# Five chunks of 32, 64, 64, 64 and 32 steps instead of four of 64, with the second chunk's work packed into the first 32 steps of a recurrence

### Which function is being tuned?

```python
# x: (32, 256, 256), cond: (32, 256); 8 experts of 128, a shared MLP of 512
shared = (silu(x @ sw1.T) * (x @ sw3.T)) @ sw2.T
s = sigmoid(x @ router_w.T + (cond @ router_t_w.T)[:, None])
topk_idx = top_k(s + router_bias, 2)             # gates: s of the two, over their sum
routed = sum_e combine[..., e] * (gelu(x @ rw1[e].T) @ rw2[e].T)
x = x + (shared + routed) / 3
xW = x @ Wx + b
h_t = tanh(h_(t-1) @ Wh + xW_t)                  # 256 steps, h_0 from cond
out = x + h
```

### What was edited?

The lengths become 32, 64, 64, 64 and 32 steps. Chunk 0 has 128 columns and is all float32; its down blocks 4 to 11 run the left half of the output first and then the right one. It is routed in a pass of its own, the other chunks in a second. Chunk 1's units run at a planned rate of 6.5 matmuls per step of the first recurrence steps, with a fourth PSUM bank for its up tiles; 8 of its 12 down blocks and its projection are float32, with no split. Chunk 2 begins at step 27, at three per step. Chunk 4 is made of split parts of 128 columns. The splits of the weights are put in other places, some into the recurrence, and the loads of x lie between those of the weights.

```diff
-STEPS = 64
-CHUNKS = TIME // STEPS
-TOK = STEPS * SEQS
+LENGTHS = [32, 64, 64, 64, 32]
+CHUNKS = len(LENGTHS)
+STARTS = [sum(LENGTHS[:c]) for c in range(CHUNKS + 1)]
+TOK = max(LENGTHS) * SEQS
+FIRST_TOK = LENGTHS[0] * SEQS
...
-LOGIT_OPS, GATE_OPS, ROUTER_OPS = 1, 23, 24
+def tokens(c):
+    return LENGTHS[c] * SEQS
+def x_at(c):
+    return KT * SEQS * STARTS[c]
+def chunk_of(t):
+    return next(c for c in range(CHUNKS) if t < STARTS[c + 1])
+TILES_OF = [tokens(c) // P for c in range(CHUNKS)]
+TILE_AT = [sum(TILES_OF[:c]) for c in range(CHUNKS)]
+ALL_TILES = sum(TILES_OF)
+ROUTE_TILES = [(0, TILES_OF[0]), (TILES_OF[0], ALL_TILES)]
+LATER_TILES = ALL_TILES - TILES_OF[0]
+LOGIT_OPS, ROUTER_OPS = 1, [22, 21]
 UP_BANKS = 3
-UNITS = ("T0 T1 T2 T3 T4 T5 D0 T6 T7 D1 T8 D2 T9 D3 T10 T11 D4 T12 D5 T13 D6 T14 D7 T15 "
-         "D8 D9 D10 D11").split()
+NEXT_BANK = 3
+FIRST_UNITS = ("T0 T1 T2 T3 D0 T4 T5 D1 T6 T7 D2 T8 T9 D3 T10 T11 D4 T12 D5 T13 D6 T14 D7 T15 D8 D9 D10 D11").split()
+LATER_UNITS = ("T0 T1 T2 T3 T4 T5 D0 T6 T7 D1 T8 D2 T9 D3 T10 T11 D4 T12 D5 T13 D6 T14 D7 T15 "
+               "D8 D9 D10 D11").split()
+UNITS = [[], FIRST_UNITS] + [LATER_UNITS] * (CHUNKS - 2)
...
+NEXT_PARTED = range(4, 8)
+NEXT_WHOLE = [b for b in range(BLOCKS) if b not in NEXT_PARTED]
...
-X_AFTER = 4
+X_AFTER = (2, 3, 4, 5)
+WH_AFTER, B_AFTER = 12, 6
...
+INPUT_LAG = [2, 3]
+AHEAD, BEHIND = 6, 4
+WARM_UPS = 7
+def block_mms(c):
+    out = []
+    for unit in UNITS[c]:
+        if c == 1 and unit[0] == "D" and int(unit[1:]) in NEXT_WHOLE:
+            out += [("whole", int(unit[1:]), m, WHOLE_COST) for m in range(KT)]
+        else:
+            out += [(unit[0], int(unit[1:]), n, 1.0) for n in range(UNIT_MMS)]
+    return out
+def input_mms(c):
+    out = [("B", m, 0, 1.0) for m in range(KT)]
+    if c == 1:
+        return out + [("input_whole", k, m, WHOLE_COST) for k in range(KT) for m in range(KT)]
+    return out + [("I", n, 0, 1.0) for n in range(3 * KT * KT)]
...
+WHOLE_COST = 3.7
+RATE, INPUT_RATE = 3, 2
+MORE_STEPS = 0
+DENSE_RATE = 6.5
...
-    c = 1
+    mms = [block_mms(c) for c in range(CHUNKS)]
+    ins = [input_mms(c) for c in range(CHUNKS)]
+    c, room = 1, 0.0
...
-        free = RATE + (t < MORE_STEPS)
+        if len(blocks[1]) < len(mms[1]):
+            room += DENSE_RATE
+        else:
+            room = RATE + (SECOND_FROM <= t < SECOND_FROM + MORE_STEPS)
         for n in range(1, CHUNKS):
-            whole, lagged = len(blocks[n]) == CHUNK_MMS, blocks[n] and blocks[n][-1] + INPUT_LAG <= t
-            if whole and len(inputs[n]) < (BIAS_MMS + INPUT_MMS if lagged else BIAS_MMS):
-                inputs[n] += [t] * INPUT_RATE
-                free -= INPUT_RATE
-        for _ in range(free):
-            if len(blocks[c]) == CHUNK_MMS and c + 1 < CHUNKS:
+            whole = len(blocks[n]) == len(mms[n])
+            lagged = whole and blocks[n][-1] + INPUT_LAG[n > 1] <= t
+            take = INPUT_RATE if whole and len(inputs[n]) < (len(ins[n]) if lagged else BIAS_MMS) else 0
+            for _ in range(take):
+                room -= ins[n][len(inputs[n])][3]
+                inputs[n].append(t)
+        while room >= 0.5:
+            if len(blocks[c]) == len(mms[c]) and c + 1 < CHUNKS:
                 c += 1
-            (blocks[c] if len(blocks[c]) < CHUNK_MMS else idle).append(t)
-    assert all(inputs[n][-1] <= n * STEPS - 3 for n in range(1, CHUNKS))
+            if len(blocks[c]) == len(mms[c]):
+                idle.append(t)
+                room -= 1
+            elif c == 2 and t < SECOND_FROM:
+                break
+            else:
+                room -= mms[c][len(blocks[c])][3]
+                blocks[c].append(t)
...
+SECOND_FROM = 27
...
-    "T0 T1 time_bias logits0 T2 T3 T4 T5 logits1 logits2 logits3 D0 T6 T7 D1 T8 D2 T9 T10 D3 T11 T12 "
-    "turn_gates0 turn_gates1 T13 spread0 T14 spread1 T15 spread2 spread3 D4 D5 D6 D7 start D8 D9 D10 D11 inputs"
+    "T0 T1 time_bias logits0 T2 T3 logits1 T4 T5 logits2 T6 T7 logits3 D0 D1 logits4 T8 T9 T10 turn_gates0 D2 D3 spread "
+    "T11 T12 T13 T14 T15 left4 left5 left6 left7 left8 left9 left10 left11 right4 right5 right6 turn_gates1 right7 "
+    "right8 right9 right10 right11 start inputs"
 ).split()
 FIRST_ACT = (
-    "x0 split0 squash0 split1 squash1 squash2 x1 split2 split3 split4 scores split5 squash3 split6 split7 "
-    "squash4 squash5 bias squash6 wh squash7 wx squash8 squash9 squash10 squash11"
+    "squash0 scores0 split0 squash1 split1 squash2 x1 squash3 scores1 squash4 split2 squash5 squash6 split3 squash7 split4 "
+    "squash8 split5 squash9 bias squash10 split6 squash11 split7 wh split8 split9 wx"
 ).split()
 FIRST_DVE = (
-    "low_x0 low0 half_silu0 low1 product0 cond pick time_bias half_silu1 product1 half_silu2 low_x1 product2 "
-    "low2 low3 low4 route0 route1 route2 low5 route3 route4 route5 route6 route7 half_silu3 route8 route9 route10 "
-    "product3 route11 route12 route13 low6 route14 route15 route16 route17 route18 route19 route20 route21 "
-    "route22 route23 split_gates low7 copy_gates bias wh product4 product5 product6 product7 product8 product9 "
-    "product10 product11 residual0 residual1"
+    "cond pick half_silu0 product0 time_bias first_route0 first_route1 first_route2 first_route3 half_silu1 product1 "
+    "first_route4 first_route5 first_route6 first_route7 half_silu2 product2 first_route8 first_route9 first_route10 "
+    "first_route11 first_route12 half_silu3 product3 first_route13 first_route14 first_route15 first_route16 "
+    "first_route17 first_route18 first_route19 first_route20 first_route21 later_route0 low0 later_route1 split_gates "
+    "later_route2 later_route3 later_route4 low_x1 product4 later_route5 product5 later_route6 later_route7 product6 "
+    "later_route8 product7 later_route9 later_route10 product8 later_route11 product9 later_route12 later_route13 "
+    "product10 later_route14 product11 later_route15 later_route16 later_route17 later_route18 later_route19 "
+    "later_route20 bias copy_gates low1 residual0 wh low2 residual1 low3 low4 low5"
...
+            def down_next(b, m):
+                col = place(f"D{b}") + m * P
+                pe.wait_ge(hs_done, BLOCKS + b + 1)
+                if b == 0 and m == 0:
+                    pe.wait_ge(x1_done, KT)
+                ins = mm(acc[:, m, :], w_raw[:, col:col + P], hs_next[:, NEXT_WHOLE.index(b), :], b == 0 and m == 0,
+                         b == BLOCKS - 1)
+                if m == KT - 1:
+                    ins.then_inc(block_done, 1)
...
-            def routing(op):
-                v, first = per_token, slice(0, FIRST_TILES)
-                top, den, inv, half = (per_tile[n][:, :] for n in ("top", "den", "inv", "half"))
-                bias, rank, t_bias_all = (per_expert(a, ALL_TILES) for a in (
+            def routing(i, op):
+                a, b = ROUTE_TILES[i]
+                n, done = b - a, router_step[i]
+                logit, score, sel, hit, mask1, mask, comb = (
+                    per_token[k][:, a:b, :] for k in ("logit", "score", "sel", "hit", "first", "mask", "comb"))
+                top, den = (per_tile[k][:, a:b] for k in ("top", "den"))
+                bias, rank, t_bias_all = (per_expert(v, n) for v in (
                     small[:, RB:RB + EXPERTS], small[:, RANK:RANK + EXPERTS], t_bias[:, :]))
-                logit, score, sel, hit, mask1, mask, comb = (
-                    v[n][:, :, :] for n in ("logit", "score", "sel", "hit", "first", "mask", "comb"))
                 if op == 0:
-                    dve.wait_ge(logits_done, CHUNKS)
+                    dve.wait_ge(logits_done, (1, CHUNKS)[i])
+                    dve.wait_ge(t_bias_copied, 1)
                 elif op == LOGIT_OPS:
-                    dve.wait_ge(score_done, 1)
+                    dve.wait_ge(score_done, i + 1)
                 else:
-                    dve.wait_ge(router_step, op)
+                    dve.wait_ge(done, op)
```

More of the change, by code:

```diff
@@ L96, with up_banks @@
 INPUT_MMS = BIAS_MMS * 3 * KT
-INPUT_LAG = 3
-AHEAD, BEHIND = 2, 4
-WARM_UPS = 10
+INPUT_LAG = [2, 3]
[14 more added lines that the diff above has]
+    return out + [("I", n, 0, 1.0) for n in range(3 * KT * KT)]
+def up_banks():
+    bank, prior, last = {}, {}, {}
+    for n, (c, i) in enumerate((c, i) for c in range(CHUNKS) for i in range(TILES)):
+        b = min(range(UP_BANKS + (c == 1)), key=lambda b: last.get(b, (-1,))[0])
+        bank[c, i], prior[c, i] = b, last[b][1] if b in last else None
+        last[b] = (n, (c, i))
+    return bank, prior, last[NEXT_BANK][1]
+UP_BANK, UP_BEFORE, LAST_IN_NEXT_BANK = up_banks()
+WHOLE_COST = 3.7
+RATE, INPUT_RATE = 3, 2
+MORE_STEPS = 0
+DENSE_RATE = 6.5
 def plan():
@@ L139, in work_tables @@
     tile_step = {}
[L140 to L144, removed]
+    for (what, i, n, _), t in zip(block_mms(c), BLOCK_STEPS[c]):
+        pe.setdefault(t, []).append((what, i, n))
+        if what == "T" and n == UNIT_MMS - 1:
```

(215 more changed lines are left out.)

259 lines of the change are left out of this document (128 added, 131 removed).

### What did one profiled run look like?

How to read it: one execution, slowest core, us unless ns; L and a number is a source line. 1 busy time by engine, 2 the same in 40 slices (tenths; PEclk the granted TensorE clock), 3 DMA queues, 4 the chain that set the end, 5 groups by cost and what they waited for, 6 DMA issues and landing times.

```text
span 226.9 us, 7474 instructions; the slowest of 8 cores (225.0 to 226.9 us)
## 1 busy us (share of the span) xinstructions
PE 222.0 (98%) x3050; PEld 196.5 (87%) x3050; DVE 104.5 (46%) x446; ACT 105.1 (46%) x636; POOL 1.6 (1%) x11
## 2 busy tenths in 40 slices
PE   7999998999999999999999999999999999999996
PEld 6899887898888888888888888888888888888885
DVE  1388661267777454545554555454542222222221
ACT  3346510277777444455554455555543333333331
POOL 2000000000000000000000000000000000000000
PEclk9996999999999999999999999999999999999999
DMA  4997036000000000520000001000000010000010
GB/s 118 294 268 264 1 105 269 3 4 0 3 3 0 6 3 0 129 108 3 1 3 4 0 3 51 0 3 3 0 6 3 3 46 3 3 0 3 4 35 14
DMA packets 5126, 10.04 MB, mean 44 GB/s; under 512 B 818, under 2 KB 2276, under 8 KB 4708
## 3 DMA queue, kind: packets, MB, share of 16 engines
q1 hardware_dynamic: 4948, 9.47, 12.9%
q10 hardware_dynamic: 144, 0.09, 0.1%
HBM read 8.48 MB, written 1.07 MB: 42 GB/s over the span
## 4 chain that ended last, share of the span: by engine, by line
PE 97%; DVE 1%; issue 0%; ACT 0%; POOL 0%; DVEq 0%; POOLq 0%
PE up L432 40%; PE rec L432 33%; PE acc L432 22%; PE spare L432 2%; DVE x L1015 0%; DVE gate_parts L943 0%; DVE gate_parts L940 0%; DVE hs_first L988 0%; DVE x L1050 0%; POOL ones L835 0%; ACT spare L797 0%; PE rec L459 0%; ACT state_parts L791 0%; POOL probe L834 0%; DVEq L987 0%
## 5 line engine op out<-in xcount | busy, mean ns | idle before, releaser
L1055 DVE TENSOR_TENSOR state_parts<-spare,state_parts 128x8 f16<-128x8 f32 x255 | 42.5, 167 | 99.8 <-ACT spare L797 99.8
L797 ACT ACTIVATE spare<-rec 128x8 f32<-128x8 f32 x256 | 41.5, 162 | 91.7 <-PE rec L432 91.7
L432 PE MATMUL rec<-state_parts,wh_hi 128*128 128x8 f16 (+1 forms) x1036 | 65.4, 169 | 0.2 <-ACT spare L797 0.2
L432 PE MATMUL rec<-state_parts,wh_lo 128*128 128x4 f16 x1020 | 64.5, 168 | 0.0
L432 PEld LDWEIGHTS rec<-state_parts,wh_lo 128*128 128x128 f16 x1020 | 42.1, 96 | 20.4
L791 ACT ACTIVATE state_parts<-rec 128x8 f16<-128x8 f32 x255 | 44.1, 173 | 11.5 <-PE rec L432 11.5
L432 PE MATMUL up<-ones 128*128 128x256 f32 x233 | 47.2, 307 | 0.0
L432 PEld LDWEIGHTS rec<-state_parts,wh_hi 128*128 128x128 f16 x1036 | 42.8, 96 | 0.4 <-issue 0.4
L432 PEld LDWEIGHTS up<-ones 128*128 128x128 f32 x233 | 32.7, 188 | 0.0
L432 PE MATMUL up<-x_hi,w_hi 128*128 128x256 f32 x124 | 31.9, 317 | 0.6 <-DVE hs_first L988 0.6
L432 PE MATMUL up<-x_lo,w_hi 128*128 128x256 f32 x124 | 30.1, 302 | 0.0
(11 more groups left out here) (94 smaller groups left out, 181.4 us busy)
## 6 DMA issues: line engine op xcount, KB each, us to landing
w_raw<-w_in SPq DMA_DIRECT2D x14, 256.0 KB, 8.7
gate_bc<-scratch SPq DMA_DIRECT2D x3, 1024.0 KB, 6.1
x<-x_in SPq DMA_DIRECT2D x4, 256.0 KB, 7.5
out<-x SPq DMA_DIRECT2D x6, 128.0 KB, 2.0
w_raw<-w_in SPq DMA_DIRECT2D x2, 128.0 KB, 3.7
small<-s_in SPq DMA_DIRECT2D x1, 256.0 KB, 10.0
out<-x SPq DMA_DIRECT2D x2, 96.0 KB, 1.9
small<-s_in ACTq DMA_DIRECT2D x1, 92.0 KB, 3.6
```

Source lines behind the costliest of these rows:

```text
L432: return pe.matmul(dst, w, v, start=start, stop=stop, skip_group_check=True)
L797: act.activation(state(t), z(t), ACT.Tanh, scale=1.0 / Z_SCALE).then_inc(h_done, 1)
L1055: dve.tensor_tensor(low_part(t), state(t), high_part(t), ALU.subtract).then_inc(h_lo_done, 1)
```

### How long did it take before?

| what | value |
|---|---|
| time, median of 3 runs (lowest, highest) | 229.92 us (229.21, 230.12) |
| the profiled execution's own time | 228.79 us |
| its span, slowest core (all cores) | 226.9 us (225.0 to 226.9) |
| PE busy | 222.0 us, 98% |
| DVE, ACT busy | 104.5 us, 105.1 us (46% each) |
| chain that ended last | PE 97%: up 40%, rec 33%, acc 22% |
| matmuls on ones, 256 columns | x233, 307 ns each |
| DMA share, 10 to 20 us and 20 to 30 us | 0.98 and 0.11 |

### Did it help?

New time over old: 1.150, so slower.

| what | value |
|---|---|
| time after, median of 4 runs (lowest, highest) | 263.58 us (263.25, 264.71) |
| before, beside it | 229.56 us |
| ratio after to before | 1.150, 95% interval 1.142 to 1.158: 15% slower |
| span of the profiled execution, slowest core | 261.4 us (226.9 before) |

What follows compares the result with a forecast made beforehand. TensorE was taken to hold the end of the head, the 255 recurrence steps and the 2.6 us behind them. 229.9 - 11 (head) + 9 (second chunk) = 227.9, taken as 227.2 us, range 222.5 to 234.0.

Steps and rivals of the forecast that it cites:

- the sum: Whole kernel: 229.9 us, less 11 in the head, plus 9 net in the second chunk's steps, gives 227.9; 227.2 taken.
- The named way to the slower side: Last chunk: 128-column split matmuls near 0.23 us each, steps of 1.05 us over 60 steps, kernel about 247 us.
- The head: Before the recurrence: halving the first chunk's tokens moves the first tanh from 41.7 to about 30.5 us, 11 us less.
- The dense stretch: Second chunk's 196 matmul-equivalents in 32 steps: steps of 6.5 take 1.05 us, 0.34 more than three; net cost near 9 us.
- The terms for the second chunk's work in the first 32 steps: First 32 steps: 8.8 us over 26 steps, about 1.0 for float32 and input products, less 0.6 given up before.
- The balance of the rest: Head against second chunk's steps: 11 us saved, near 9 us given back, 227.9 us before the adjustment to 227.2.
- The rival cause: Experiments' rival: dense stretch (35 to 68 us) or something else of the second half; clock still falls near 154 us, about 269 us.

### Why was the prediction wrong?

The prediction was 227.2 us (222.5 to 234.0), most likely faster; the kernel took 263.58 us, 15% more than before. The main cause of the measured outcome is the last chunk's width: its matmuls stream 128 columns where the others stream 256. They begin at 150.5 us, mostly one in a step at first, beside two of 256 columns, and in the slowest core TensorE's granted clock falls from 1.00 to 0.50 (from 2.4 to 1.2 GHz) at about 154.6 us and stays there for the last 103 steps. These steps take 1.01 us each instead of 0.71. With that chunk's matmuls widened to 256 columns, half of them useless, and nothing else changed, the kernel took 232.75 us, 30.8 us less.

- **The step that failed: the sum had no term for TensorE's clock.** Each stretch was priced by durations of the kernel before, nearly all of them at full clock, as if the clock belonged to the chip and not to the work. The profile before held warnings: matmuls on ones stood wherever work was missing, and the granted clock was already 0.86 on average between 10 and 20 us. A second kernel confirms the mechanism: the old one, with only its matmuls on ones narrowed to 128 columns, took 246.98 us instead of 229.32.
- **The named way to the slower side saw the place and missed the mechanism.** It priced a 128-column matmul of split operands (one of the three float32r products of high and low parts) at 0.23 us and a step of three at 1.05 us, which gave about 247 us (248 by its own terms). At full clock a step of three such matmuls took 0.71 us, just like one of wide ones, until the clock fell, and 0.96 us after it. The loss then also reached the steps of 256-column matmuls behind the chunk, which took 1.07 us at half the clock.
- **The head: forecast 11 us less, measured 6.4 us less.** The first tanh came at 35.3 us in the slowest core, not at 30.5. In seven of eight cores TensorE worked at half the pace between 10 and 20 us; in the slowest core that began while it waited for weights that came at 8.06 us. The core that kept its pace throughout had its first tanh at 27.3 us, so the work itself had been overestimated by some 3 us. With 16 matmuls on ones of 512 columns put into the head alone, the first tanh came at 30.6 us and the kernel took 258.93 us, 4.7 less.
- **The dense stretch was priced nearly right.** The terms for the second chunk's work in the first 32 steps came to a net 9.2 us; 10.1 us were measured to step 30, in the changed kernel and with its two losses of clock mended alike.
- **The balance of the rest came out as forecast, in part by luck.** With the last chunk widened and the head filled, the kernel took 227.69 us, 0.6% less than before (ratio 0.9937, interval 0.991 to 0.9963). The first chunk of half the size shortens the head by 10.9 us and lengthens the first 30 steps by 10.1: the work moved, and little was saved. That the time is so near the forecast's 227.2 us is luck: the fills, which no term of the sum had, took back about the 3 us by which the head's work had been overestimated.
- **The rival cause, the dense stretch bringing the clock down, is ruled out** by the widened chunk, whose clock stayed at 1.00 behind the same dense stretch, and by the old kernel with narrow matmuls on ones, whose clock fell without one.

At half the clock TensorE shows as fully busy, and the three matmuls on ones per step that had held the full clock in the old kernel did not bring it back in the last 40 us. The Trainium skill, "TensorE: Matmul & The Clock Gate", section "What's actually happening", states that the clock is throttled by default and activity releases the throttle, with half and full speed as the two states. The trace agrees on the two states (0.50 and 1.00 in the stretches).

What stays open: what the gate counts. In the old kernel, half as many matmuls on ones of 256 columns lost the clock (234.8 us), and twice as many of 128 columns, the same columns in a step, lost it too (291.66 us), where the kernel as it was kept it and took 229.32 us. Neither the width nor the columns of a step decides alone. Whether ten matmuls on ones at the start, as in the old kernel, instead of the seven of the changed one would have saved the head was not tried.

### What carries over to other kernels?

When a change makes TensorE's matmuls narrower or fewer in some stretch, price that stretch at half the clock as one of the cases, and with it everything behind it: here the full clock did not come back to the end. A busy share of 100% says nothing about it: read the granted clock, and the pitch of one known group of matmuls, in each stretch. Where the time is set by a chain and TensorE has room, streaming columns for nothing can be the cheap choice: here twice the columns in the last chunk saved 30.8 us.

### What was not expected of the hardware?

- A fall can be sticky. The three 256-column matmuls per step that kept 1.00 for 40 us and more in the old kernel left it at 0.50 from 217 us to the end in the new one. Holding the clock and regaining it are not the same task. In the head, where float32 matmuls of 128 columns ran back to back, the clock did come back in the slowest core, at 24.6 us, some 16 us after its fall.
- In the head the fall is not the same in all cores. In one execution of the changed kernel the first tanh came between 27.3 and 35.3 us in the eight cores, and the slowest counts. With the last chunk widened and no fills, it came between 26.7 and 35.8 us; with fills in the head as well, between 29.5 and 30.8 us. What decides it is open: with the chunk widened and no fills, one core waited 1.0 us in all for its first transfers and kept the clock, and in the changed kernel one that waited 0.56 us lost it. The cores that kept it without fills had spans of 222.1 to 222.9 us, where with fills the spans were 224.6 to 225.9: by these spans I estimate that a cheaper way to hold the clock there could give some 3 us more; it was not tried.
- The granted clock is not always recorded. In the run with the widened last chunk, core 0 shows 1.00 between 10 and 20 us and core 6 as well, but core 0 has the pace of half the clock:

```profile
10.00:20.00 10.00, 10.00 (x49) 10.00 (x49) 4.48 (x25) 2.50 (x7) 0.00 (x0) 1.00 0.99 313
```

```profile
10.00:20.00 10.00, 9.97 (x87) 9.71 (x87) 7.25 (x34) 4.84 (x12) 0.00 (x0) 1.00 0.97 313
```

49 matmul records against 87 of the same program. The Trainium skill, "TensorE: Matmul & The Clock Gate", section "Seeing it yourself", calls the clock events of a trace unreliable; this pair of rows agrees.
